# Layer-2 products shared between VectorE and ScalarE in a recommender kernel

**Profiler page.** One profiled execution on the slowest core, in us unless ns is written; L12 is line 12 of the kernel. 1 busy time (PEld: TensorE's weight loads), 2 busy tenths in 40 slices (PEclk: granted clock), 3 DMA queues, 4 the chain that ended last, 5 costly groups with the idle time before them and its releaser, 6 DMA issues.

```text
span 626.0 us, 10928 instructions
## 1 busy us (share of the span) xinstructions
PE 517.1 (83%) x4092; PEld 231.1 (37%) x4092; DVE 570.5 (91%) x260; ACT 470.4 (75%) x1417; POOL 451.1 (72%) x305
## 2 busy tenths in 40 slices
PE   1798879798888988989798888989798888989418
PEld 1344343343333343334344343334344344333103
DVE  0999999999999999998999999999999999999520
ACT  1345769797876988786988878687888889786772
POOL 6787979797886979778787978788787978353000
PEclk9999979898997999989999999999999999999957
DMA  5323030313122030302213030312213030100000
GB/s 148 103 87 106 16 105 18 102 34 86 50 68 67 27 109 9 104 26 73 64 43 93 16 103 19 93 43 66 71 41 96 13 105 20 34 1 2 1 0 0
DMA packets 16078, 35.42 MB, mean 57 GB/s; under 512 B 7253, under 2 KB 7641, under 8 KB 16026
## 3 DMA queue, kind: packets, MB, share of 16 engines
q0 software_dynamic: 12288, 33.57, 18.3%
q1 hardware_dynamic: 3738, 1.15, 0.8%
HBM read 34.70 MB, written 0.01 MB: 55 GB/s over the span
## 4 chain that ended last, share of the span: by engine, by line
DVE 40%; PE 34%; issue 17%; ACT 5%; POOL 2%; DMA 1%; DVEq 0%; ACTq 0%
DVE prods L273 27%; DVE zprods L290 13%; PE ps L502 13%; PE ps L477 6%; PE ps L592 5%; PE ps L545 5%; ACT zprods L366 2%; POOL gathered L219 2%; PE ps L584 2%; PE ps L532 2%; ACT squares L324 1%; PE ps L554 1%; ACT relus L339 1%; DMA gathered<-in_tbl,idx 0%; PE ps L579 0%
## 5 line engine op out<-in xcount | busy, mean ns | idle before, releaser
L273 DVE TENSOR_TENSOR prods<-ps,xt 128x2048 f32<-128x2048 f32 x192 | 427.4, 2278 | 13.5 <-ACT xt L318 13.5
L219 POOL DMA_INDIRECT gathered<-in_tbl,idx x256 | 245.9, 960 | 78.2 <-issue 73.8
L366 ACT ACTIVATE zprods<-zprods,bias_sb 128x256 f32<-128x256 f32 x512 | 253.8, 506 | 5.7 <-DVE zprods L290 5.7
L207 POOL TENSOR_TENSOR inner<-xt 128x3072 f32<-128x3072 f32 (+2 forms) x45 | 205.0, 4584 | 38.8 <-ACT xt L318 38.6
L502 PE MATMUL ps<-prods,w_sb 128*32 128x512 f32 x1536 | 212.8, 622 | 22.6 <-DVE prods L273 22.4
L290 DVE TENSOR_TENSOR zprods<-ps,u_sb 128x2048 f32<-128x2048 f32 x64 | 145.7, 2279 | 12.2 <-ACT zt L375 9.1
L477 PE MATMUL ps<-ident,gathered 128*128 128x128 f32 x512 | 88.1, 300 | 55.4 <-DVE prods L273 37.9
L318 ACT ACTIVATE xt<-ps 128x512 f32<-128x512 f32 x128 | 75.6, 591 | 46.9 <-PE ps L477 46.8
L477 PEld LDWEIGHTS ps<-ident,gathered 128*128 128x128 f32 x512 | 60.4, 153 | 133.5 <-issue 124.9
L366 ACT ACTIVATION_READ_ACCUMULATOR zprods<-zprods,bias_sb 128x1 f32 x512 | 101.8, 199 | 0.0
L545 PEld LDWEIGHTS ps<-pick_sb,relus 128*128 128x128 f32 x544 | 68.4, 195 | 53.5 <-ACT relus L339 30.4
(11 more groups left out here) (23 smaller groups left out, 124.1 us busy)
## 6 DMA issues: line engine op xcount, KB each, us to landing
gathered<-in_tbl,idx POOLq DMA_INDIRECT x256
wt<-in_w_top SPq DMA_DIRECT2D x1, 512.0 KB, 4.3
idx<-in_ids SPq DMA_DIRECT2D x1, 128.0 KB, 2.0
zt<-in_dense SPq DMA_DIRECT2D x1, 128.0 KB, 4.2
wt<-in_w_top SPq DMA_DIRECT2D x1, 128.0 KB, 4.4
ident<-in_identity SPq DMA_DIRECT2D x1, 64.0 KB, 2.0
w_sb<-in_w SPq DMA_DIRECT2D x1, 64.0 KB, 1.9
out_y<-y SPq DMA_DIRECT2D x4, 1.5 KB
```

The costliest lines, as they stand in the source:

```text
L207: return engine.tensor_tensor(into, x[:, :, :, 0:n], x[:, :, :, P * d:P * d + n], ALU.mult)
L219: pool.indirect_dma_start(out=gathered[:, t % 2, f, :], out_offset=None, in_=tables[f], in_offset=bass.IndirectOffsetOnAxis(ap=idx[:, F * ...
L273: nc.vector.tensor_tensor(piece(prods[:, (NP * t + n) % RING, :]), over_f(x_bank(g, c)[:, :]), over_g(columns(t, f, c)), ALU.mult).then_in ...
L366: last = nc.scalar.activation(z, z, ACT.Relu, bias=bias12_sb[:, o:o + 1], accum_out=zt[:, s, O + o:O + o + 1])
```

**Timings so far.**

- time, median of 3: 634.03 us (626.31 to 634.07)
- profiled execution, its own time: 628.09 us
- its span: 626.0 us
- VectorE (DVE) busy: 570.5 us, 91%
- TensorE (PE) busy: 517.1 us, 83%
- ScalarE (ACT) busy: 470.4 us, 75%
- GpSimd (POOL) busy: 451.1 us, 72%

**Task.**

```python
# e: B x 16 x 256 (B = 2048), gathered from 16 tables by ids; x = xk = e
for i in range(3):
    z = einsum('bfe,bge->bfge', x, xk).reshape(B, 256, 256)   # channels x e
    z = relu(einsum('bcl,oc->bol', swapaxes(z, 1, 2), Ws[i]) + bs[i][None, :, None])  # as the source has it
    z = sum(z, axis=-1)                                        # B x 16
    outs.append(z)
    xk = broadcast_to(z[:, :, None], (B, 16, 256))
h = concatenate(outs + [dense_ctx], axis=1)                    # B x 64
h = relu(h @ W_top1 + b_top1); h = relu(h @ W_top2 + b_top2)
y = h @ W_top3
```

**Modification.** The first ten of the sixteen z of layer 2 stay with VectorE. The last six are done by ScalarE: a copy of U, all 16 outputs x 16 features, with z of the partition as its scale, written to the places where VectorE's product for this g stood. `zprods` now has one place for each layer and output, so a layer product waits for the sum of the same part of the tile before, and no longer for the third-last one. The new buffer takes more room (8192 columns in place of 6144), and the ring of `prods` goes from 5 to 4.

```diff
-RING = 5
-ZRING = 3
+RING = 4
+BY_SCALAR = 6
-        zprods = sb("zprods", [P, ZRING, PIECE])
+        zprods = sb("zprods", [P, L - 1, O, F, F])
+        zscaled = sem("zscaled")
 # VectorE, layer_product(s, i)
-                if n >= ZRING:
-                    dve.wait_ge(zsummed, n - ZRING + 1)
-                z = ps_z[s % 2][:, O * layer:O * (layer + 1)]
-                u = u_sb[:, s % 2, layer, HALF * half:HALF * (half + 1), :]
-                into = zprods[:, n % ZRING, :].rearrange("p (o g f) -> p o g f", o=HALF, g=F)
-                nc.vector.tensor_tensor(into, z.unsqueeze(1).unsqueeze(3).to_broadcast([P, HALF, F, F]),
-                                        u.unsqueeze(2).to_broadcast([P, HALF, F, F]),
+                if s:
+                    dve.wait_ge(zsummed, n - NZ + 1)
+                gs = F - BY_SCALAR if layer else F
+                z = ps_z[s % 2][:, O * layer:O * layer + gs]
+                outputs = slice(HALF * half, HALF * (half + 1))
+                u = u_sb[:, s % 2, layer, outputs, :]
+                nc.vector.tensor_tensor(zprods[:, layer, outputs, 0:gs, :],
+                                        z.unsqueeze(1).unsqueeze(3).to_broadcast([P, HALF, gs, F]),
+                                        u.unsqueeze(2).to_broadcast([P, HALF, gs, F]),
                                         ALU.mult).then_inc(zprods_ready, 1)
 # ScalarE, layer_sum(s, i, start, stop)
                     act.wait_ge(zprods_ready, n + 1)
+                    if layer:
+                        act.wait_ge(zscaled, s + 1)
-                    z = zprods[:, n % ZRING, FF * m:FF * (m + 1)]
+                    z = zprods[:, layer, HALF * half + m, :, :]
+            def scale_u(s):
+                act.wait_ge(z1_ready, s + 1)
+                for g in range(F - BY_SCALAR, F):
+                    last = nc.scalar.activation(zprods[:, 1, :, g, :], u_sb[:, s % 2, 1, :, :], ACT.Copy,
+                                                scale=zt[:, s, O + g:O + g + 1])
+                last.then_inc(zscaled, 1)
 # ScalarE, order of a tile
                 clip(t, "B")
                 if more:
                     evacuate(t + 1, 2, 1)
+                if steps:
+                    scale_u(t - 1)
                 clip(t, "inner")
                 if steps:
                     layer_sum(t - 1, 2, 0, 4)
 # ScalarE, the end
             keep_z(LAST)
+            scale_u(LAST)
             layer_sum(LAST, 2)
```

**After the run.** The kernel now needs 1.3% less time.

The changed kernel took 620.53 us in the median of four runs (616.27 to 622.83), beside 631.28 us before (626.31 to 634.07). The ratio is 0.9869, 95% interval 0.9827 to 0.9911: 1.3% faster, about 8 us (the two medians as such lie 10.8 us apart, but single executions of one kernel differ by up to 8 us). The profiled execution has a span of 618.3 us, 7.7 us less than that of before.

A forecast was written before the change was run, and what follows sets the result against it. The prediction took VectorE to bound the kernel: 24 us saved at most, a third lost to waits between engines, leaving 16 us. From 628 and 634 this gave 612 and 618, stated as 614 us, between 602 and 626.

The forecast's parts named there:

- VectorE sets the pace and gets 1.6 us a tile: VectorE's layer-2 products: cut from 2048 to 1280 columns, each saves some 0.8 us, 1.6 us a tile, with VectorE nearly always busy.
- The full 24 us: VectorE's saving over the whole kernel: 1.6 us in each of fifteen tiles, 24 us at most; the last tile not counted.
- The prediction's 35.7 us a tile: VectorE's work for one batch tile: twelve feature products of 2.22 us and four layer products of 2.28 us.
- the six copies cost 1.9 us and mostly vanish in a gap: ScalarE ahead of the inner clip: six copies, about 0.3 us each, mostly swallowed by its 2.13 us idle for TensorE.
- the buffers matter little: Layer buffers and product ring: a whole tile to come free, and four slots still leave a contraction 6.6 us.
- a third of the gain would be lost to four in-order engines waiting for each other: All tiles: engines within 8% of the pitch wait for each other, layer-2 products for first sums foremost; 16 us remain.
- its starts 612 and 618: Forecast times after a 16 us gain: 612 from the profiled 628, 618 from the median 634; together given as 614.
- The feared other side: ScalarE's strided copies cost 0.5 us each, over 36 us a tile, holding VectorE up: about 642 us; slower by over 2%, 0.06.

**Why the prediction was wrong.**

**The cause.** The change gives VectorE 1.6 us a tile, but in the tiles that also carry the top network, ten of fifteen, TensorE has too much in front of the transposes for the next tile and comes late to them, ScalarE's evacuations behind them come late, and VectorE waits for these: 14.9 us in the middle of the kernel, where it was 2.3 us. With the top network of the first thirteen batch tiles left out of both kernels the change was worth 25.6 us (623.96 to 598.33); with it, about 8 us (ratio 0.9869). The pitch of a tile fell from 35.17 to 33.56 us in the four tiles without top-network work, and the ten tiles with it gained 0.9 us together. Whether the products on TensorE or the clips that go with them on ScalarE weigh more was not separated by a run; that TensorE is late on its own account is read from the trace, where it works through the same 16.3 us without a pause before and after.

**That VectorE sets the pace and gets 1.6 us a tile: right.** The layer-2 product of 1280 columns took 1486 ns in place of 2278, and where nothing else held it VectorE's pitch was 33.56 us, 1.61 less. The full 24 us came too, 25.6, once the top network was out of the way. The prediction's 35.7 us a tile was some 0.5 us too long, because it added up the lengths of records that overlap; from start to start a product takes 2.20 us and the tile 35.17.

**That the six copies cost 1.9 us and mostly vanish in a gap: right in effect, short in size.** They took 2.4 us, 0.40 us from start to start and not 0.3. The 0.3 had been scaled up from copies half as wide, and those read PSUM where these read SBUF; no run separates the two. The Trainium skill, in "VectorE: DVE Perf Modes", section "The TRN2 errata — SBUF-src ops pay a fixed extra latency per instruction", gives ScalarE from SBUF 224 cycles and one per element at 1.2 GHz, an estimate of 0.40 us for 256 elements; the trace agrees with its 0.40 us. Made as well while VectorE still did all sixteen, the copies gave a ratio of 1.0004 to the kernel before, and left away from the changed kernel they gave back only some 0.6%.

**That the buffers matter little: right.** With them changed and nothing else the ratio was 1.0035 (1.0002 to 1.0068), and VectorE waited in the whole changed kernel 0.5 us for a slot of the ring of four.

**That a third of the gain would be lost to four in-order engines waiting for each other: the step that failed.** Two thirds were lost: the term was 8 us, about 16 were missing, and 620.53 us within the stated 602 to 626 does not mend that. The forecast took one share for all tiles from busy times averaged over 40 us, 31.6 us of TensorE in 35.7, and thought first of VectorE's layer-2 products waiting for the sums. Those waits hardly moved, 3.0 to 3.4 us. It was the waits for evacuations that grew, from 2.3 to 14.9 us, and only in tiles of one kind. The place to look was the trip at the tile's boundary: TensorE transposes, ScalarE evacuates both halves of a block with a clip and five layer sums between them, and VectorE's product starts. In the kernel before, at full clock, the second half was ready 0.7 us before VectorE came to it, and that was all the room (0.5 to 0.7 us in tiles 8 to 14, all at full clock). The change took 1.6 us of it: one shortened layer product brought VectorE 0.8 us earlier to where the transposes may start, while TensorE came to them when it always had (1.97 us late in place of 1.17), and the other, which covers the trip, was 0.8 us shorter itself. VectorE stood still for 0.82 us.

**Two slips in the prediction's sums** change little. The mean of its starts 612 and 618 is 615 and not 614, and its own figures leave ScalarE 1.5 us of idle time and not 1.3.

**What the clock adds.** Counting the tiles so that the fifth is the first with top-network work, tiles 10, 11 and 14, at a granted clock of 1.00, took 35.03, 34.48 and 34.48 us, 0.6 to 0.7 us less than before. Tiles 5 to 9, with mean clocks of 0.92 to 0.99, took 181.4 us together, 1.1 us more than before. So at full clock about 1 us of the 1.6 is lost to the late transposes, and dips take more. One dip in the kernel after, by window:

```profile
330.00:334.00 4.00, 2.54 (x20) 1.26 (x20) 2.88 (x2) 4.00 (x16) 3.09 (x4) 1.00 0.39 110
334.00:336.00 2.00, 2.00 (x15) 0.74 (x14) 2.00 (x2) 1.52 (x6) 1.17 (x2) 0.76 0.31 100
336.00:338.00 2.00, 2.00 (x12) 0.92 (x12) 2.00 (x2) 0.74 (x2) 0.07 (x1) 0.50 0.24 66
338.00:340.00 2.00, 2.00 (x24) 0.60 (x20) 2.00 (x2) 1.65 (x1) 2.00 (x1) 0.89 0.03 8
```

TensorE's waits ahead of it, in its own timeline:

```profile
332.05 0.63 PE L495 MATMUL ps<-ident,gathered 128*128 128x128 f32 x4 [0.53 <-DVE prods L275]
333.62 1.06 PE L563 MATMUL ps<-pick_sb,relus 128*128 128x16 f32 x8 [0.93 <-ACT relus L344]
```

TensorE had been busy 2.54 of 4 us, waiting 0.53 us for VectorE and 0.93 us for a clip that ScalarE made late; then the clock was at 0.50, the 1.2 GHz level, just where the boundary's transposes and evacuations stand. A dip by itself need not cost anything: without the top network the kernel before had a clock of 0.85 to 0.95 in every tile and still kept its pitch of 35.16 or 35.17 us in thirteen of fourteen. How much of the ten tiles' loss is the clock's and how much the late transposes' was not separated by a run. As an estimate from the three tiles at 1.00, full clock throughout would have given some 6 us in place of 0.9, and the remaining 10 of the 16 would be the late transposes.

**The feared other side** was copies of 0.5 us each that make ScalarE the limit at 36 us a tile. They took 0.40 us, and no run shows ScalarE as the limit. The wait that it named, for late evacuations, is the one that grew; it came from TensorE's lateness and not from the copies.

**What stays open.** Whether the top network's products could stand elsewhere in TensorE's order, so that the transposes are not behind them, or whether TensorE's load as such forbids 33.6 us, was not tried. With half of the contractions of the squares and of the products inside a block left out, tile 11 took 33.63 us at full clock, with its top-network products in their old places: there the relief ahead of the transposes was enough. Tile 7, also at full clock but right behind a tile with dips, still took 35.77 us, and that kernel as a whole took 647.54 us, at a lower clock. The trip was followed here for one kind of tile (11 and 14); in the others the waits for evacuations stand at the same boundary, but other top-network products stand around it.

**What to carry to other kernels.**

Before crediting an engine's saving to every iteration, sort the iterations by what else they carry, and work the sum out for each kind; an average over stretches hid here that four tiles would gain 1.6 us and ten almost nothing. For each kind, follow the tightest trip between in-order engines (transpose, evacuation, product) and write down how long before its use the last piece is ready: that, here 0.7 us, and not an engine's busy share, is the room for a shorter pitch. And see where the shortened instructions stand. One that brings its engine sooner to where the trip starts takes its saving off the room, and one that covers the trip does so again.

**What the runs showed of the hardware.**

TensorE with less work ran slower. With 16 of its matrix products a tile left out, some 2.15 us of its work, the mean granted clock was 0.889 in place of 0.964, and the kernel took 647.5 us in place of 620.5. In the kernels without top network it went the other way round: the one before, with the longer pitch, had a clock of 0.85 to 0.95 in tiles 1 to 14, the changed one, with the shorter pitch, 1.00 in all of them. TensorE's waits for the transposes' release, 40 to 560 us, in the one with the longer pitch:

```profile
PE ps L475 <- DVE prods L274: 44.9, 39, 2.8
```

and in the one with the shorter pitch:

```profile
PE ps L493 <- DVE prods L276: 35.0, 45, 1.2
```

The longest pause for transposes was 2.8 us there and 1.2 us here; over all of TensorE's waits in the stretch it was 2.8 and 1.5 us. All its waits together were not shorter with the faster VectorE but longer, 91 us in place of 81. So the lower clock went with the longer single pauses and not with more idle time. That the pauses bring it about is not shown: the dip shown above came behind pauses of 0.53 and 0.93 us.

GpSimd came out as the next limit, at the same pitch. In the changed kernel without top network it went from inner products (13.64 us) to sixteen gathers and back every 33.5 to 33.6 us, and waited for another engine's data only once, before its last inner products, when no gathers were left to make. That is also VectorE's own sum, 14 products at 2.20 and 2 at 1.40 us. In that kernel's waits, 40 to 560 us, GpSimd's one wait for ScalarE and TensorE's fourteen for GpSimd:

```profile
POOL inner L211 <- ACT xt L324: 10.3, 1, 10.3
```
```profile
PE ps L548 <- POOL inner L211: 13.9, 14, 1.1
```

A further cut of VectorE's work alone would, by this, bring little or nothing in these tiles; that was not tried.
